# Two Mamba scans with interleaved part copies and a halved last group, a one-operation group variance, and warm-up products that wait for the last maximum

### Which function is being tuned?

```python
def _gn(v, G=32, eps=1e-05):            # groups of two channels
    g = v.reshape(B_, G, C_ // G, H_, W_)
    m = jnp.mean(g, axis=(2, 3, 4), keepdims=True)
    s = jnp.var(g, axis=(2, 3, 4), keepdims=True)
    return ((g - m) / jnp.sqrt(s + eps)).reshape(v.shape)

# Mamba step of L0 (four 16-channel chunks) and L2: state per channel and 16 state numbers
hst = hst * dA + (dt_t * u_t)[:, :, None] * B_t[:, None, :]
y_t = jnp.einsum('bdn,bn->bd', hst, C_t)

# L1: attention of 8 heads over 256 pixels, each row cut to its `keep` largest scores
sparse = jnp.where(attn >= kth, attn, -jnp.inf)
p = jax.nn.softmax(sparse, axis=-1)

# L3: weights from a wavelet mean, return x * sigmoid(relu(y @ W1.T) @ W2.T)

x = x + _L0_conv_ref(_gn(x), ...)       # layer norm, Mamba, MLP, 1x1 convolution, silu
x = x + _L1_conv_ref(_gn(x), ...)       # attention
x = x + _L2_conv_ref(_gn(x), ...)       # Mamba
x = x + _L3_conv_ref(_gn(x), ...)
```

### What does the change do?

- Scans: ScalarE makes the four decays of group 1 between the part copies rather than behind them; TensorE subtracts ahead of the zero products, `combine_pe` moves behind the sums of group 0 and four zero products of the first scan are gone; the last group is scanned in two halves, and read and summed as two states, one, and one.
- In front of the scans, ScalarE's |dt| no longer waits for VectorE's `base`; `base` waits for |dt|.
- Group variance: one VectorE operation from PSUM, with epsilon added by a matmul ahead; the copy of the mean comes behind it. The last layer's scale and shift are two independent operations.
- The 14 zero products ahead of the masks wait for all 64 counts of `best` rather than 50.
- The direct B and C weights of the second scan are read as broadcast columns, without GpSimd's copies; GpSimd's later weight copies of layer 0 wait for `xs`.

```diff
-        gn_mean, gn_var, gn_dsq, gn_rs = (sb(f"gn_{k}", [64, 1]) for k in ("mean", "var", "dsq", "rs"))
+        gn_mean, gn_var, gn_rs = (sb(f"gn_{k}", [64, 1]) for k in ("mean", "var", "rs"))
+        gn_eps = sb("gn_eps", [64, 2])
...
                 ins.then_inc(const["direct0"], 1)
+                if g == 0:
+                    pool.wait_ge(xs_ready[0]["high"], 1)
             pool.tensor_scalar(diag_D[0][:], W["ident"], W["l0_D"], None, ALU.mult).then_inc(const["diag0"], 1)
...
             pool.tensor_scalar(bdt_1[2][:], W["l2_bdt"], 1.0, None, ALU.add).then_inc(const["bdt_1"], 1)
-            for g in range(2):
-                pool.tensor_copy(direct[:, g], W["l2_wBC"][:, NS * g:NS * g + PER].unsqueeze(2).to_broadcast([P, PER, P])
-                                 ).then_inc(const["direct2"], 1)
             for k in range(POOL_HEADS):
...
             at = GN_BANK[s]
+            pe.wait_ge(const["gn_eps"], 2)
+            pe.matmul(psum[0:64, at, 0:2], W["pair_avg"], gn_eps[:], start=True, stop=False)
             pe.wait_ge(GN["aggr"], s + 1)
-            pe.matmul(psum[0:64, at, 0:2], W["pair_avg"], gn_mv[:], start=True, stop=True)
+            pe.matmul(psum[0:64, at, 0:2], W["pair_avg"], gn_mv[:], start=False, stop=True)
             pe.matmul(psum[0:64, at, 2:3], W["pair_diff"], gn_mv[:, 0:1], start=True, stop=True).then_inc(GN["pair"], 1)
...
-            pe.wait_ge(const[f"direct{s}"], which + 1)
+            if s == 0:
+                pe.wait_ge(const["direct0"], which + 1)
             for j in range(PER):
-                ins = pe.matmul(two_banks((B_BANK, C_BANK)[which][0])[:, j, :], direct[:, which, j, :], u[:], start=True, stop=True)
+                column = (direct[:, which, j, :] if s == 0
+                          else W["l2_wBC"][:, NS * which + j:NS * which + j + 1].to_broadcast([P, P]))
+                ins = pe.matmul(two_banks((B_BANK, C_BANK)[which][0])[:, j, :], column, u[:], start=True, stop=True)
             ins.then_inc(MB[("b_ready", "c_ready")[which]], 1)
...
-        def sum_states(pe, s, g, half):
-            pe.wait_ge(MB["read"], nth(s, "read", g + 1 + (half if g == NCH - 1 else 0)))
-            for j in range(PER // 2 * half, PER // 2 * (half + 1)):
+        def sum_states(pe, s, g, states, reads):
+            pe.wait_ge(MB["read"], nth(s, "read", reads))
+            for j in states:
                 ins = pe.matmul(bank(MAMBA_BANK["y"]), W["ident"], read[g][:, j, :], start=False, stop=(g == NCH - 1 and j == PER - 1))
...
             pe.matmul(bank(MAMBA_BANK["y"]), diag_D[s][:], u[:], start=True, stop=False)
-            pe.wait_ge(m["abs"], nth(s, "abs", 1))
-            keep_warm(pe, MAMBA_BANK["dt"], 3)
             subtract_pe(pe, s, 1)
...
                 subtract_c_pe(pe, 0)
+            pe.wait_ge(m["base"], nth(s, "base", 1))
+            keep_warm(pe, MAMBA_BANK["dt"], 3)
             pe.wait_ge(const["sel0" if s == 0 else "sel2"], 1)
...
             spread_group(pe, s, 0, 2, B_BANK[2])
-            keep_warm(pe, MAMBA_BANK["dt"], 4 if s == 0 else 8)
+            if s == 2:
+                keep_warm(pe, MAMBA_BANK["dt"], 8)
+            pe.wait_ge(m["read"], nth(s, "read", 1))
+            spread_group(pe, s, 1, 1, C_BANK[1])
+            sum_states(pe, s, 0, (0, 1), 1)
+            pe.wait_ge(m["b_copied"], nth(s, "b_copied", 1))
+            spread_group(pe, s, 0, 3, B_BANK[3])
+            sum_states(pe, s, 0, (2, 3), 1)
             if s == 0:
                 combine_pe(pe)
-            pe.wait_ge(m["read"], nth(s, "read", 1))
-            spread_group(pe, s, 1, 1, C_BANK[1])
-            sum_states(pe, s, 0, 0)
-            pe.wait_ge(m["b_copied"], nth(s, "b_copied", 1))
-            spread_group(pe, s, 0, 3, B_BANK[3])
-            sum_states(pe, s, 0, 1)
             pe.wait_ge(m["scanned"], nth(s, "scanned", 2))
             spread_group(pe, s, 1, 3, C_BANK[3])
-            sum_states(pe, s, 1, 0)
+            sum_states(pe, s, 1, (0, 1), 2)
             pe.wait_ge(m["b_copied"], nth(s, "b_copied", 2))
             spread_group(pe, s, 1, 2, C_BANK[2])
-            sum_states(pe, s, 1, 1)
-            for g in range(2, NCH):
-                for half in range(2):
-                    sum_states(pe, s, g, half)
+            sum_states(pe, s, 1, (2, 3), 2)
+            sum_states(pe, s, 2, (0, 1), 3)
+            sum_states(pe, s, 2, (2, 3), 3)
+            sum_states(pe, s, 3, (0, 1), 4)
+            sum_states(pe, s, 3, (2,), 5)
+            sum_states(pe, s, 3, (3,), 6)
...
             group_pairs_pe(pe, 0)
-            keep_warm(pe, 5, 5)
+            keep_warm(pe, 5, 3)
             pe.wait_ge(xhat_ready, 1)
...
             gate_pe(pe)
-            pe.wait_ge(AT["best"], TILES * 3 + QT)
+            pe.wait_ge(AT["best"], TILES * 4)
             keep_warm(pe, WARM_BANK, 14)
...
-            act.wait_ge(m["base"], nth(s, "base", 1))
+            act.wait_ge(m["dt_ps"], nth(s, "dt_ps", 1))
             act.activation(abs_v[:], bank(MAMBA_BANK["dt"]), ACT.Abs, bias=W[f"l{s}_bdt"]).then_inc(m["abs"], 1)
...
-        def decays_act(act, s, g):
-            for j in range(PER):
+        def decays_act(act, s, g, states=range(PER)):
+            for j in states:
                 ins = act.activation(decay[g][:, j, 1:L], minus_dt[:, 1:L], ACT.Exp, scale=rates[s][:, PER * g + j:PER * g + j + 1])
-            ins.then_inc(MB["decays"], 1)
+            if j == PER - 1:
+                ins.then_inc(MB["decays"], 1)
...
                 act.copy(split_of(0, 1, 0), parts_of(0, 1, 0)).then_inc(m["c_high"], 1)
+            decays_act(act, s, 1, (0,))
             third_act(act, s)
+            decays_act(act, s, 1, (1,))
             if s == 0:
...
                 act.copy(split_of(0, 1, 64), parts_of(0, 1, 64)).then_inc(m["c_second"], 1)
+            decays_act(act, s, 1, (2,))
+            if s == 0:
                 act.wait_ge(m["c_left_ps"], 2)
                 act.copy(split_of(0, 1, 96), parts_of(0, 1, 96)).then_inc(m["c_third"], 1)
-            decays_act(act, s, 1)
+            decays_act(act, s, 1, (3,))
             copy_b_act(act, s, 2)
...
             dve.wait_ge(n["pair"], s + 1)
-            dve.tensor_copy(gn_dsq[:], at[:, 2:3])
+            dve.tensor_scalar(gn_var[:], at[:, 2:3], at[:, 2:3], at[:, 1:2], ALU.mult, ALU.add).then_inc(n["var"], 1)
             dve.tensor_copy(gn_mean[:], at[:, 0:1]).then_inc(n["mean"], 1)
-            dve.drain()
-            dve.scalar_tensor_tensor(gn_var[:], gn_dsq[:], gn_dsq[:], at[:, 1:2], ALU.mult, ALU.add).then_inc(n["dsq"], 1)
-            dve.wait_ge(n["dsq"], s + 1)
-            dve.tensor_scalar(gn_var[:], gn_var[:], GN_EPS, None, ALU.add).then_inc(n["var"], 1)
         def group_apply_dve(dve, s, out, x):
+            dve.wait_ge(GN["mean"], s + 1)
             dve.wait_ge(GN["rs"], s + 1)
...
             dve.wait_ge(const["bdt_1"], 1 if s == 0 else 2)
-            dve.wait_ge(m["dt_ps"], nth(s, "dt_ps", 1))
+            dve.wait_ge(m["abs"], nth(s, "abs", 1))
             dve.tensor_scalar(base[:], bank(MAMBA_BANK["dt"]), bdt_1[s][:], 1.0, ALU.add, ALU.max).then_inc(m["base"], 1)
...
+        def scan_dve(dve, g, states, drive):
+            flat = state[g][:, states, :].rearrange("p j t -> p (j t)")
+            dve.tensor_tensor_scan(flat, decay[g][:, states, :].rearrange("p j t -> p (j t)"),
+                                   drive[:, states, :].rearrange("p j t -> p (j t)"), 0.0, ALU.mult,
+                                   ALU.add).then_inc(MB["scanned"], 1)
+        def read_dve(dve, g, states):
+            dve.tensor_tensor(read[g][:, states, :], state[g][:, states, :], two_banks(C_BANK[g])[:, states, :],
+                              ALU.mult).then_inc(MB["read"], 1)
         def mamba_scan_dve(dve, s):
...
             for g in range(NCH):
-                flat = state[g].rearrange("p j t -> p (j t)")
-                drive = flat
+                drive = state[g]
                 if g in POOL_GROUPS:
...
-                    driven_to = state[g] if g == 0 else two_banks(B_BANK[g])
-                    drive = driven_to.rearrange("p j t -> p (j t)")
+                    drive = state[g] if g == 0 else two_banks(B_BANK[g])
                     dve.wait_ge(m["b_ready"], nth(s, "b_ready", g + 1))
-                    dve.tensor_tensor(driven_to, dtu[:].unsqueeze(1).to_broadcast([P, PER, L]), two_banks(B_BANK[g]),
+                    dve.tensor_tensor(drive, dtu[:].unsqueeze(1).to_broadcast([P, PER, L]), two_banks(B_BANK[g]),
                                       ALU.mult).then_inc(m["driven"], 1)
...
                 dve.wait_ge(m["decays"], nth(s, "decays", g + 1))
-                dve.tensor_tensor_scan(flat, decay[g][:].rearrange("p j t -> p (j t)"), drive, 0.0, ALU.mult,
-                                       ALU.add).then_inc(m["scanned"], 1)
+                whole = slice(0, PER if g < NCH - 1 else PER // 2)
+                scan_dve(dve, g, whole, drive)
```

(37 more changed lines are left out.)

### Where does the old version spend its time?

How to read it: one execution, slowest core, us unless ns; L and a number is a source line. 1 busy time by engine, 2 the same in 40 slices (tenths; PEclk the granted TensorE clock), 3 DMA queues, 4 the chain that set the end, 5 groups by cost and what they waited for, 6 DMA issues and landing times.

```text
span 145.9 us, 1830 instructions; the slowest of 8 cores (142.4 to 145.9 us)
## 1 busy us (share of the span) xinstructions
PE 113.9 (78%) x562; PEld 65.0 (45%) x562; DVE 99.7 (68%) x272; ACT 84.9 (58%) x191; POOL 40.2 (28%) x71
## 2 busy tenths in 40 slices
PE   6979988985898886669974998649978989758820
PEld 2327744863343573112321694235634656435410
DVE  1532895979274168999679999779143599999252
ACT  3077869798197148999999802223610879970000
POOL 1494000699997810000092000000001002810010
PEclk9999999999999998555576555995999999996895
DMA  3997000000000000000000000000000000000000
GB/s 125 197 310 219 1 0 4 2 0 2 2 0 0 0 0 4 0 0 0 0 0 0 2 2 0 0 2 4 0 0 4 0 0 0 0 0 0 0 0 18
DMA packets 762, 3.29 MB, mean 23 GB/s; under 512 B 112, under 2 KB 176, under 8 KB 624
## 3 DMA queue, kind: packets, MB, share of 16 engines
q1 hardware_dynamic: 752, 3.18, 7.9%
HBM read 3.11 MB, written 0.07 MB: 22 GB/s over the span
## 4 chain that ended last, share of the span: by engine, by line
PE 43%; DVE 21%; issue 14%; ACT 13%; POOL 4%; DVEq 2%; POOLq 0%; ACTq 0%
PE psum L389 8%; DVE top L1024 6%; POOL state_all L285 4%; PE psum L430 4%; PE psum L604 4%; DVE read_all L1058 3%; PE psum L547 3%; PE psum L568 3%; ACT above L823 3%; PE psum L462 3%; PE psum L542 2%; ACT attn L803 2%; PE psum L616 2%; DVE state_all L979 2%; PE psum L406 2%
## 5 line engine op out<-in xcount | busy, mean ns | idle before, releaser
L389 PE MATMUL psum<-zeros 128*128 128x512 bf16 x84 | 24.3, 432 | 1.2 <-DVE zeros L1148 1.2
L462 PE MATMUL psum<-read_all,table_mid 128*128 128x256 f32 x64 | 17.9, 416 | 5.0 <-DVE read_all L986 5.0
L568 PE MATMUL psum<-above,push 128*128 128x256 bf16 x42 | 14.3, 373 | 7.2 <-ACT above L823 7.0
L823 ACT ACTIVATE above<-attn,neg_top 128x256 bf16<-128x256 f32 x42 | 18.6, 511 | 0.6 <-DVE neg_top L998 0.6
L285 POOL TENSOR_TENSOR state_all<-dtu,b_copy 128x1024 f32<-128x1024 f32 x4 | 10.5, 2630 | 27.1 <-ACT b_copy L768 27.1
L1024 DVE MAX8 top<-psum 128x8 f32<-128x256 f32 x42 | 15.2, 419 | 2.3 <-PE psum L568 2.3
L279 POOL TENSOR_TENSOR gn_rs<-gn_var,neg_half 64x1 f32<-64x1 f32 x4 | 2.2, 552 | 50.7 <-DVE gn_var L931 50.7
L462 PEld LDWEIGHTS psum<-read_all,table_mid 128*128 128x128 f32 x64 | 12.1, 205 | 8.7 <-DVE read_all L986 7.3
L979 DVE TENSOR_TENSOR_SCAN state_all<-decay,state_all 128x1024 f32<-128x1024 f32 x6 | 14.8, 2473 | 1.1 <-POOL state_all L285 0.7
L763 ACT ACTIVATE decay<-minus_dt,rate 128x255 f32<-128x255 f32 x32 | 13.6, 497 | 1.2 <-DVE minus_dt L956 1.2
L389 PEld LDWEIGHTS psum<-zeros 128*128 128x128 bf16 x84 | 8.1, 107 | 12.3 <-issue 6.1
(11 more groups left out here) (243 smaller groups left out, 220.0 us busy)
## 6 DMA issues: line engine op xcount, KB each, us to landing
table_late<-in_late SPq DMA_DIRECT2D x1, 1200.0 KB, 11.4
table_mid<-in_mid SPq DMA_DIRECT2D x1, 749.5 KB, 6.8
table_early<-in_early SPq DMA_DIRECT2D x1, 401.0 KB, 3.1
rows<-in_rows SPq DMA_DIRECT2D x1, 352.0 KB, 11.9
rows<-in_rows SPq DMA_DIRECT2D x1, 208.0 KB, 12.1
table_first<-in_first SPq DMA_DIRECT2D x1, 128.5 KB, 2.7
out<-out_sb SPq DMA_DIRECT2D x1, 64.0 KB, 2.0
```

The source lines that it names most:

```text
L389: pe.matmul(bank(k, P, 512), zeros[:, 0:P], zeros[:], start=True, stop=True)
L462: ins = pe.matmul(bank(MAMBA_BANK["y"]), W["ident"], read[g][:, j, :], start=False, stop=(g == NCH - 1 and j == PER - 1))
L568: ins = pe.matmul(psum[:, SCORE_BANK[h], L * t:L * t + L], push[:], above[:, n % RING, :], start=False, stop=True, skip_group_check=True)
L823: act.activation(above[:, n % RING, :], attn[:, t, :], ACT.Relu, bias=neg_top[:, 1 + r, t:t + 1]).then_inc(AT["above"], 1)
```

### How fast was the old version?

| | us |
|---|---|
| time, median of 3 runs (range) | 147.87 (147.77 to 147.97) |
| time of the profiled execution | 147.71 |
| its span, slowest core | 145.9 |
| spans of cores 0 to 7 | 142.6, 144.0, 145.9, 142.6, 142.6, 145.9, 142.4, 142.6 |
| busy on core 2: PE, DVE, ACT, POOL | 113.9, 99.7, 84.9, 40.2 |

### What was predicted before the run?

The prediction took the chain through scans and group norms, plus the slow cores' clock, as the bound: 1.0 + 0.7 + 1.0 + 1.7 + 0.3 = 4.7 us off gives 143.2, 0.9 for the clock gives 142.3 us, range 140.3 to 144.3.

### What happened to the run time?

The kernel now needs 2.5% less time.

The changed kernel takes 144.48 us, median of 4 runs (143.66 to 144.69); the kernel before, run beside it, 147.92. The ratio is 0.9746, with a 95% interval of 0.9694 to 0.9798: 2.5% faster, some 3.4 to 3.8 us. The forecast was 142.3 us with a range of 140.3 to 144.3, so the median lies 0.2 us above the range; the ratio, put on the 147.87 us that the forecast started from, gives 144.1 us, inside it.

A forecast was written before the change was run, and what follows sets the result against it.

The forecast's parts named there:

- Faster, by parts of a chain: Whole kernel: shorter waits and operations at many places of the chain take off 4.7 us; faster by over 0.2%, chance 0.95.
- First scan up to the last group: First scan: decays in ScalarE's gaps and four fewer zero products on TensorE start the last group 1.0 us earlier.
- The halves of the last group: Ends of both scans: TensorE's first sums hide under the second half, 0.7 us; y after the second scan, 1.0 us.
- The variance and the last operations: Four group norms: one operation saves 0.45 us each, 1.7 us with slack lost; last scale and shift give 0.2.
- |dt| ahead of the base: ScalarE's |dt|, held by the table load until 114.5 us: the swap gives 0.1 us.
- The clock in TensorE's turns of the masked rows: Turns on core 2: about 1.4 us lost to a low clock goes with somewhat better than even odds, taken as 0.9.
- its other side: Late clock: 14 zero products at 1.2 GHz delay the turns, the thinner first scan slows too; 148.3 us, slower chance 0.03.

### Why was the prediction right in its direction and too low by 2 us?

**The main cause.** The kernel before took 147.9 us, the changed one 144.5. The time is that of the slowest core. The chain that every core walks became 3.26 us shorter (139.80 to 136.54 us from start to last operation, between two cores that are among the quickest in the attention and at the end of the second scan), in the two scans, the group norms and the last scale and shift. On top of it, the warm-up products that now wait for the last maximum keep TensorE from turning the masked rows at 1.2 GHz: that line alone in the kernel before gave 145.95 us, 1.9 less, and taken out of the changed kernel it cost 1.8 us at the median (146.32). Together these would be 5.2 us. Some 0.9 was lost again because the change also cut the zero products behind the first group statistics from five to three: with five the changed kernel took 143.61. The remaining 0.9 us of 5.2 lies in the clock of the later stages: with the five products, the slowest core took 5.58 instead of 4.75 us at the end of the second scan, at a granted clock of 0.68, and 9.73 instead of 9.41 us in the turns, while in the kernel before with the late warm-up products no core was slow at the end of the scan. Why the clock falls there stays open.

**Faster, by parts of a chain: right.** The prediction took 4.7 us for the parts of the chain and 0.9 for the clock, 5.6 in all. Undisturbed cores show 3.26 for the chain. The clock in the turns gave more than 0.9, and the start and the end of the second scan took nearly all of that back, so that the forecast came as close as 2 us is partly luck.

**First scan up to the last group, 1.0 us: right size, wrong reason.** It gave the gain to the decays in ScalarE's gaps. The stretch from dt*u to the last group's scan went from 16.00 to 14.98 us. With the decays put back behind the part copies it was 15.28, so the interleaving (with the combining matmuls and four zero products moved) has 0.3 of it. The other 0.7 is the order of TensorE: the subtractions no longer stand behind three zero products, and ScalarE's wait for one fell from 0.97 to 0.25 us. The prediction did not name that part of the diff. It did expect GpSimd and VectorE to block each other as before; they blocked each other more: GpSimd's second multiply started 1.2 us earlier by the interleaving, met a scan, and took 4.35 instead of 3.43 us.

**The halves of the last group, 0.7 and 1.0 us: the term that was mis-sized most.** Both scans gained 0.34 us where the clock was full (5.10 to 4.76 and 5.09 to 4.75). Two things were left out. VectorE's chain grew by 0.25 us, as each further scan and read waits for the one before; and only the end of TensorE's sums is hidden, whose wait at y fell from 1.49 to 0.89. For the second scan the prediction took part of a slow clock as a gain; but of the changed kernel's cores five of eight still need 5.6 us there. With the last group whole the kernel took 145.77 us, 1.3 more, of which the two stretches explain 0.7; each core also lost 0.3 us in the attention, at a place that has nothing to do with the halves.

**The variance and the last operations, 1.9 us: measured 1.4.** The four terms are 0.05 us at the start, 0.40 and 0.34 at the second and third group norm, and 0.61 behind y, with the fourth norm and the last scale and shift; with the three operations back, the last three norms cost 0.42, 0.41 and 0.42 us, and the time went from 143.61 to 144.30. At the first little is left: the matmul with epsilon waits for the same load as the others and stands ahead of them on a TensorE at half speed. On core 2 the new operation starts there at 5.12 us, the old copy at 4.90. The new operation is also longer, 0.28 instead of 0.15 us.

**|dt| ahead of the base, 0.1 us: nothing to see.** From the second xs to dt*u it is 6.35 us where it was 6.36; the table load holds |dt|, as the prediction said.

**The clock in TensorE's turns of the masked rows, 0.9 us at better than even odds: right mechanism, half the size.** It was priced at 1.4 us for the turns of core 2 times its odds. Of the 3.3 us by which cores 2 and 5 were longer, 1.45 stood in the turns, 0.7 at the end of the second scan, and 1.3 ahead of the first mask; this last share stayed, as six of eight cores of the changed kernel have it. In 8 of 10 executions of the kernel before beside these runs some core had a span of 145.8 to 146.2 us, which in the trace belongs to the two cores with slow turns. What it leaves: on core 0 of the changed kernel the zero products themselves were slow and held up the first turns, 10.53 instead of 9.41 us from the first mask to the attention's result (`oT`). TensorE there:

```profile
91.73 3.14 PE L390 MATMUL psum<-zeros 128*128 128x512 bf16 x7
94.71 1.04 PE L613 MATMUL psum<-table_mid,read_all 128*128 128x128 f32 x8
```

The first mask began at 92.51, and the first turns could have begun at about 93.5; they began at 94.71. The prediction named this as its other side; it occurs, but costs 1.1 us on one core in eight and 0.2 to 0.4 us on four, and nothing on the other three. The 148.3 us given for that side had no terms that add up to it.

**The step that was left out.** The thinner start was not priced; that cost 0.9 us. The prediction feared half speed in the first scan, where four zero products went, as part of its other side; no traced core shows it (14.97 or 14.98 us from dt*u to the last group on all eight). The two products that went at 5 us were left out. On core 6 the first layer norm ran at half speed, dt*u came at 18.42 instead of 16.4 us, and that core was the slowest of the traced execution. Such a start occurred on 8 of 32 traced cores with three products and on none of 32 with five, and with five products put back alone the changed kernel took 143.61 instead of 144.48 us.

### What carries over to other kernels?

When the time is that of the slowest of several cores, split a change into what it takes off every core, seen between undisturbed cores, and what it does to the tail of the others; here 3.3 us and 1.9 us, and the second came from one wait. Put filler matmuls right against the work that they are for, and count them before any are taken away: two at the start cost 0.9 us, while the idle 3.1 us ahead of the turns cost 1.9. And when TensorE feeds a chain of short copies, look first at what stands ahead of the small matmul in its queue, as three zero products cost 0.7 us there.

### What did the runs show of the hardware that was not expected?

- TensorE can run at half speed with a granted clock of 1.00 in the records: 5 to 13 us on core 6 of the changed kernel, where a pair of matmuls of the layer norm took 1.11 instead of 0.64 us. At the start of a program the durations have to be read, not the clock column.
- Whether a core starts slow differs from execution to execution with the same program: cores 2 and 6 compute the same image, and only core 6 was late; one of four executions of the changed kernel took 143.66 us with no core above 141.9, the others had one at 142.6 to 142.9.
- GpSimd's multiply took 2.36 us beside a scan whose drive lies in PSUM, and 4.35 us beside a scan with both inputs in SBUF that began 0.1 us before it.
